# Routed layer of a decoder: rank by one comparison, gather that writes normalised transposed tokens, masked query copies, mask and residuals added in PSUM, second scale as a row

### What does this kernel compute?

```python
def _L0_ffn_ref(x, w_router, W_qkv, W_out, g1, g2, W1, W2, W3):
    scores = x @ w_router
    _, idx = jax.lax.top_k(scores, CAP)                       # CAP = 64
    x_sel = jnp.take_along_axis(x, idx[:, :, None], axis=1)
    h = rmsnorm(x_sel, g1)
    qkv = (h @ W_qkv.T).reshape(Bq, CAP, 3, H, HD)            # H = 16, HD = 8
    q, k, v = jnp.moveaxis(qkv, 2, 0)
    att = jnp.einsum('bqhd,bkhd->bhqk', q, k) / math.sqrt(HD)
    att = jnp.where(mask, -jnp.inf, att)                      # mask: causal over the slots
    att = jax.nn.softmax(att, axis=-1)
    o = jnp.einsum('bhqk,bkhd->bqhd', att, v).reshape(Bq, CAP, Dq)
    x_attn = o @ W_out.T
    h2 = rmsnorm(x_sel + x_attn, g2)
    x_ff = jax.nn.silu(h2 @ W1.T) * (h2 @ W2.T) @ W3.T
    x_proc = x_sel + x_attn + x_ff
    out = x.at[jnp.arange(Bq)[:, None], idx].set(x_proc)
    return out
...
x = _layernorm(x + _L0_ffn_ref(x, ...), axis=-1)
```

### What does the change do?

- Rank: `before` holds -2^-125 where a token is earlier and 0 elsewhere; one pass computes (score row - own score) > `before` and sums it. The score row comes from a matmul of the router weights (as equal columns) with the transposed tokens.
- Gather: `slotted` is the one-hot of the ranks times each token's rms scale (the power on GpSimd is of all tokens, asked for ahead of the ranks); a matmul of `xs[1]` with it writes the normalised tokens transposed, and the eviction multiplies by g1.
- Queries: one projection in place of a padded one for each head group; the eviction writes four copies, each with all but one head in four masked to zero. Keys likewise are one projection, used whole. The causal mask is added in PSUM by a matmul, and the row maxima are taken from PSUM.
- The residual xs is added in PSUM: the gathered tokens by `pick` matmuls, in both orientations (`xrT_bank`, `xr_bank`), and the doubled tokens (`ident2`) ahead of the scatter, one bank for each token tile; the layer norm reads those banks directly.
- Second norm: the scale is no longer applied ahead of the feed-forward. It is made into a row (diagonal matrix, ones matmul) and multiplied on to both raw products; tanh comes behind that.
- `w_routed` has 1798 columns in place of 2562.

The diff, cut to its core (lines that it removes from the TensorE, ScalarE and VectorE blocks are in the functions above and left out here):

```diff
@@ -50,6 +50,8 @@
 LN_EPS, RMS_EPS = 1e-5, 1e-6
 MAGIC = 1.5 * 2.0 ** 23
+TINY = 2.0 ** -125
 PARTS = 3
@@ -68,7 +70,7 @@
     ones = np.ones((P, P))
     i = np.arange(P)
     j = np.arange(S)
-    before = np.stack([(j[None, :] < (i[:, None] + P * t)) for t in range(TPB)], 1)
+    before = np.stack([np.where(j[None, :] < (i[:, None] + P * t), -TINY, 0.0) for t in range(TPB)], 1)
     r = np.arange(2 * CAP) % CAP
     slot = np.broadcast_to(r[None], (P, 2 * CAP))
     routed_mask = np.where(np.arange(CAP)[None, :] <= r[:, None], 0.0, NEG)
...
@@ -782,109 +789,113 @@
             pe.wait_ge(ld_wr, 16)
...
+            idle(1)
+            pe.wait_ge(xsT_ready, 2)
             ps = for_dve()
...
+            mm(ps[:, 0:S], c_router, xsT[1][:, :], start=True, stop=True).then_inc(dve_full, 1)
             idle(9)
...
+            pe.wait_ge(slotted_ready, 1)
+            ps = for_dve(hT_ready, 1)
             for k in range(TPB):
...
+                last = mm(ps[:, 0:P], xs[1][:, k, :], slotted[:, k, :], start=(k == 0), stop=(k == TPB - 1))
             last.then_inc(dve_full, 1)
...
             pe.wait_ge(hT_ready, 1)
...
+            ps = for_dve(qC_ready, 1)
+            mm(ps[:, 0:CAP], c_wq, hT[0][:, 0:CAP], start=True, stop=True).then_inc(dve_full, 1)
+            ps = for_acc(kC_ready, 1)
+            mm(ps[:, 0:CAP], c_wk, hT[0][:, 0:CAP], start=True, stop=True).then_inc(acc_full, 1)
             ps = for_dve(vC_ready, 1)
             mm(ps[:, 0:D], hT[0], c_wv, start=True, stop=True).then_inc(dve_full, 1)
...
+            pe.wait_ge(qC_ready, 1)
+            pe.wait_ge(kC_ready, 1)
+            pe.wait_ge(ident2_ready, 1)
             for r in range(2):
...
+                ps = for_act(lessC_ready, r + 1)
+                for j in range(HPG):
+                    half, par = divmod(j, 2)
+                    for n in range(2):
+                        rows = slice(ROWS * (2 * r + n), ROWS * (2 * r + n + 1))
+                        mm(ps[half * CAP:(half + 1) * CAP, n * 512 + par * CAP:n * 512 + (par + 1) * CAP],
+                           qC[rows, j, :], kC[rows, :], start=(par == 0), stop=False)
+                for n in range(2):
+                    mm(ps[:, n * 512:n * 512 + P].rearrange("p (a k) -> p a k", a=2), identb[:, :],
+                       routed_maskb[:, :].rearrange("p (o k) -> p o k", o=1).to_broadcast([P, 2, CAP]),
+                       start=False, stop=True).then_inc(scoresC_full, 1)
+            pe.wait_ge(pick_ready, 1)
+            ps = for_acc(pickT_ready, 1)
+            for k in range(TPB):
+                last = nc.tensor.transpose(ps[0:CAP, k * P:(k + 1) * P], pick[:, k, :], ident)
+            last.then_inc(acc_full, 1)
+            for r in range(2):
                 pe.wait_ge(probsC_ready, r + 1)
                 ps = for_act(probsCT_ready, r + 1)
                 for n in range(2):
                     last = nc.tensor.transpose(ps[:, n * P:(n + 1) * P], pC[:, 2 * r + n, :], ident)
                 last.then_inc(act_full, 1)
+            xrT_bank = for_acc(h2T_ready, 1)
+            for k in range(TPB):
+                mm(xrT_bank[:, 0:CAP], xs[1][:, k, :], pick[:, k, :], start=(k == 0), stop=False)
             pe.wait_ge(vC_ready, 1)
...
             pe.wait_ge(probsCT_ready, 2)
...
+            ctx_banks = [for_dve(unnormC_used, par + 1) for par in range(2)]
+            for half in range(2):
+                for i in range(HPG):
+                    n = half * HPG + i
+                    for par, ps in enumerate(ctx_banks):
+                        rows = slice(par * CAP, (par + 1) * CAP)
                         last = mm(ps[0:CAP, n * (HD + 1):(n + 1) * (HD + 1)], pCT[rows, i, half * CAP:(half + 1) * CAP],
...
+                                  vC9[rows, HPG * i + 2 * half + par, :], start=True, stop=True)
+                        if n == 2 * HPG - 1:
+                            last.then_inc(dve_full, 1)
+            xr_bank = for_dve(rms_ready, 2)
+            for k in range(TPB):
+                mm(xr_bank[0:CAP, 0:D], pick[:, k, :], xs[1][:, k, :], start=(k == 0), stop=False)
+            idle(2)
             pe.wait_ge(oC_ready, 1)
             ps = for_act(oCT_ready, 1)
             nc.tensor.transpose(ps[:, 0:CAP], oC[0][0:CAP, :], ident[0:CAP, 0:CAP]).then_inc(act_full, 1)
             idle(1)
             pe.wait_ge(oCT_ready, 1)
...
+            mm(xrT_bank[:, 0:CAP], c_wo, oCT[0][:, 0:CAP], start=False, stop=True).then_inc(acc_full, 1)
+            mm(xr_bank[0:CAP, 0:D], oCT[0][:, 0:CAP], c_wo, start=False, stop=True).then_inc(dve_full, 1)
+            pe.wait_ge(h2T_ready, 1)
+            for n, w in enumerate((c_w1, c_w2)):
+                ps = for_act(raw_ready, n + 1)
                 for c in range(FC):
                     last = mm(ps[:, c * CAP:(c + 1) * CAP], w[:, c * P:(c + 1) * P], h2T[0][:, 0:CAP],
                               start=True, stop=True)
...
+                last.then_inc(act_full, 1)
+            pe.wait_ge(diag_ready, 1)
+            ps = for_dve(gate_scaled, 1)
+            mm(ps[:, 0:CAP], ones[0:CAP, :], rms2_diag[:, :], start=True, stop=True).then_inc(dve_full, 1)
+            delta_bank = for_dve(delta_ready, 1)
+            mm(delta_bank[0:CAP, 0:D], oCT[0][:, 0:CAP], c_wo, start=True, stop=False)
+            pe.wait_ge(ident2_ready, 1)
+            y_banks = [for_dve(xs_ready, 3) for k in range(TPB)]
+            for k, ps in enumerate(y_banks):
+                mm(ps[:, 0:D], ident2[:, :], xs[1][:, k, :], start=True, stop=False)
             idle(3)
             pe.wait_ge(gate_ready, 1)
...
             for c in range(FC):
...
+                last = mm(delta_bank[0:CAP, 0:D], gate[0][:, c * CAP:(c + 1) * CAP], c_w3[:, c * P:(c + 1) * P],
+                          start=False, stop=(c == FC - 1))
             last.then_inc(dve_full, 1)
...
             pe.wait_ge(delta_ready, 1)
             pe.wait_ge(pickT_ready, 1)
...
+            for k, ps in enumerate(y_banks):
+                mm(ps[:, 0:D], pickT[0:CAP, k, :], delta[0][0:CAP, :], start=False, stop=True).then_inc(dve_full, 1)
             cut_rings(RINGS_D)
             idle(6)
             layer_T(2, 0)
...
@@ -1198,27 +1209,31 @@
             act.wait_ge(ld_wr, 16)
...
+            acc_bank = slots[RINGS_B["acc"][0]]
+            act.wait_ge(acc_full, 1)
+            copy(kC, acc_bank[:, 0:CAP]).then_inc(kC_ready, 1)
             for r in range(2):
                 act.wait_ge(lessC_ready, r + 1)
                 nc.scalar.activation(pC[:, 2 * r:2 * r + 2, :].rearrange("p i n -> p (i n)"),
                                      sC[:, 2 * r:2 * r + 2, :, :].rearrange("p i a k -> p (i a k)"), ACT.Exp, scale=SCALE)\
                     .then_inc(probsC_ready, 1)
+                if r == 0:
+                    act.wait_ge(acc_full, 2)
+                    copy(pickT[0:CAP, :, :], acc_bank[0:CAP, 0:TPB * P].rearrange("p (t n) -> p t n", t=TPB))\
+                        .then_inc(pickT_ready, 1)
             for r in range(2):
                 ps = from_pe()
                 copy(pCT[:, 2 * r:2 * r + 2, :].rearrange("p i n -> p (i n)"), ps[:, 0:2 * P]).then_inc(probsCT_ready, 1)
             ps = from_pe()
             copy(oCT[0][:, 0:CAP], ps[:, 0:CAP]).then_inc(oCT_ready, 1)
...
+            act.wait_ge(acc_full, 3)
+            nc.scalar.activation(h2T[0][:, 0:CAP], acc_bank[:, 0:CAP], ACT.Copy, scale=c_g2).then_inc(h2T_ready, 1)
+            for dst in (up, gate):
+                ps = from_pe()
+                copy(dst[0][:, 0:FC * CAP], ps[:, 0:FC * CAP]).then_inc(raw_ready, 1)
+            act.wait_ge(up_ready, 1)
+            nc.scalar.activation(up_tanh[0][:, 0:FC * CAP], up[0][:, 0:FC * CAP], ACT.Tanh, scale=0.5)\
+                .then_inc(up_tanh_ready, 1)
             layer_T(2, 0)
             ps = from_pe()
             copy(xoT[:, :], ps[:, 0:W]).then_inc(xoT_ready, 1)
...
@@ -1321,7 +1336,7 @@
                 n = B * k + b
                 for t in range(TPB):
-                    last = v.bn_stats(stats[:, n, t, :], yb[:, t, :])
+                    last = v.bn_stats(stats[:, n, t, :], yb[t])
                 link(last)
                 for t in range(TPB):
                     last = v.bn_aggr(mean_var[:, n, t, :], stats[:, n, t, :])
...
@@ -1526,97 +1541,94 @@
                 step_B(s)
...
             for k in range(TPB):
...
+                last = v.tensor_tensor_reduce(out=junk[:, k * D:(k + 1) * D], in0=xs[1][:, k, :], in1=xs[1][:, k, :],
+                                              scale=1.0, scalar=0.0, op0=ALU.mult, op1=ALU.add,
+                                              accum_out=rms[:, 0, k:k + 1])
             link(last)
...
+            v.tensor_scalar(rms[:, 0, :], rms[:, 0, :], 1.0 / D, RMS_EPS, ALU.mult, ALU.add).then_inc(rms_ready, 1)
+            v.tensor_copy(routed_maskb[:, :], routed_mask)
+            v.tensor_scalar(ident2[:, :], ident, 2.0, None, ALU.mult).then_inc(ident2_ready, 1)
```

(151 more changed lines are left out.)

87 lines of the change are left out of this document (15 added, 72 removed).

### What did one profiled run look like?

One profiled execution on the slowest core, in us unless ns is written; L12 is line 12 of the kernel. 1 busy time (PEld: TensorE's weight loads), 2 busy tenths in 40 slices (PEclk: granted clock), 3 DMA queues, 4 the chain that ended last, 5 costly groups with the idle time before them and its releaser, 6 DMA issues.

```text
span 177.3 us, 2682 instructions; the slowest of 8 cores (174.3 to 177.3 us)
## 1 busy us (share of the span) xinstructions
PE 143.9 (81%) x962; PEld 78.4 (44%) x962; DVE 94.7 (53%) x266; ACT 63.5 (36%) x125; POOL 35.3 (20%) x88
## 2 busy tenths in 40 slices
PE   7959998788299999998687878896999979898220
PEld 2645775454023443343342555454975632544110
DVE  1397596346167998846257253242784242156733
ACT  2149769316512997675100122111101102402320
POOL 0042548410224245310010100101611010010001
PEclk9995799999855999999999999999988888888755
DMA  6898111221000000000006994000000000000000
GB/s 158 257 285 304 44 63 55 52 85 63 23 0 2 0 4 0 0 4 0 0 0 224 316 308 205 0 0 0 0 0 4 0 0 0 0 0 4 2 0 15
DMA packets 2923, 10.96 MB, mean 62 GB/s; under 512 B 460, under 2 KB 1757, under 8 KB 2398
## 3 DMA queue, kind: packets, MB, share of 16 engines
q1 hardware_dynamic: 2478, 9.77, 17.0%
q10 hardware_dynamic: 432, 1.02, 2.1%
HBM read 10.33 MB, written 0.46 MB: 61 GB/s over the span
## 4 chain that ended last, share of the span: by engine, by line
PE 51%; DVE 14%; issue 13%; DMA 8%; ACT 6%; POOL 3%; SPq 2%; POOLq 0%; DVEq 0%; ACTq 0%
DMA kh_buf<-neg_dram 6%; PE bank L694 5%; PE bank L602 4%; PE bank L910 3%; PE bank L927 3%; PE bank L661 3%; PE act_ring L938 3%; PE act_ring L679 3%; PE act_ring L614 2%; PE bank L549 2%; SPq L453 2%; PE bank L514 2%; DVE maxB L1420 2%; DMA k_dram<-kh_buf 2%; POOL rstd L1776 2%
## 5 line engine op out<-in xcount | busy, mean ns | idle before, releaser
L514 PE MATMUL act_ring<-identb 128*128 128x512 bf16 x84 | 24.1, 405 | 0.0
L1420 DVE TENSOR_REDUCE maxB<-bank 128x1 f32<-128x512 f32 x32 | 19.9, 683 | 7.0 <-PE bank L661 6.8
L1776 POOL TENSOR_TENSOR rstd<-var_eps,minus_half 128x2 f32<-128x2 f32 x6 | 4.2, 697 | 64.9 <-DVE var_eps L1665 38.9
L1122 ACT ACTIVATE sp_buf<-sp_buf,neg_max 128x128 f32<-128x128 f32 (+1 forms) x32 | 12.0, 445 | 6.0 <-DVE neg_max L1399 5.9
L661 PE MATMUL bank<-kh_buf,qv_buf 64*128 64x512 bf16 x32 | 10.2, 444 | 4.6 <-DMA kh_buf<-neg_dram 3.3
L514 PEld LDWEIGHTS act_ring<-identb 128*128 128x128 bf16 x84 | 8.1, 103 | 8.5 <-issue 5.1
L514 PE MATMUL bank<-identb 128*128 128x512 bf16 x38 | 11.1, 431 | 0.0
L1391 DVE TENSOR_TENSOR sp_buf<-bank,rel_q 128x512 f32<-128x512 f32 x12 | 8.1, 684 | 3.0 <-PE bank L602 2.9
L679 PE MATMUL act_ring<-qB,kh_buf 64*128 64x256 bf16 x64 | 9.6, 270 | 0.0
L1399 DVE TENSOR_REDUCE neg_max<-sp_buf 128x2 f32<-128x512 f32 (+1 forms) x12 | 8.1, 678 | 2.5 <-POOL sp_buf L1783 2.5
L602 PE MATMUL bank<-big 32*128 32x128 f32 (+1 forms) x64 | 7.8, 375 | 2.0 <-DVE sp_buf L1391 2.0
(11 more groups left out here) (265 smaller groups left out, 263.5 us busy)
## 6 DMA issues: line engine op xcount, KB each, us to landing
big<-in_light_consts SPq DMA_DIRECT2D x1, 2596.5 KB, 12.0
early<-in_w_light SPq DMA_DIRECT2D x1, 1920.0 KB, 17.0
wr<-in_w_routed SPq DMA_DIRECT2D x1, 1281.0 KB, 15.8
early<-in_w_xattn SPq DMA_DIRECT2D x1, 837.5 KB, 8.7
cst<-in_consts ACTq DMA_DIRECT2D x1, 544.0 KB, 6.6
wf<-in_w_ffn SPq DMA_DIRECT2D x1, 520.0 KB, 13.3
we<-in_w_xa SPq DMA_DIRECT2D x1, 384.5 KB, 11.6
k_dram<-kh_buf SPq DMA_DIRECT2D x1, 384.0 KB, 3.3
```

Source lines behind the costliest of these rows:

```text
L514: mm(bank[:, 0:512].rearrange("p (k n) -> p k n", n=P), identb[:, :], identb[:, :].rearrange("p (o n) -> p o n", o=1).to_broadcast([P, 512 ...
L1122: last = nc.scalar.activation(probs[:, n % 4, k * keys:(k + 1) * keys], scores[:, n % NSC, k * keys:(k + 1) * keys], ACT.Exp, bias=neg_max ...
L1420: v.tensor_reduce(maxB[:, b, t, 2 * pair + i:2 * pair + i + 1], ps[:, :], AX.X, ALU.max)\
```

### How fast was the old version?

| | before |
|---|---|
| time, median of 3 runs (lowest to highest) | 178.87 us (178.54 to 179.07) |
| profiled execution: its time | 179.24 us |
| profiled execution: span of the slowest core | 177.3 us (cores: 174.3 to 177.3) |
| busy over the span: PE, DVE, ACT, POOL | 143.9, 94.7, 63.5, 35.3 us |
| last norm of layer 2 written (xs ready) | 92.5 us |
| last norm of the routed layer written | 121.7 us |
| in_w_light: issue to landing | 17.0 us, issued at 92.95 us |

### What was predicted before the run?

The prediction took the latency of the routed layer's chain of short, dependent steps as the bound. Gains, less about 1.25 us paid back by the feed-forward, summed to 8.4 us, giving 170.8 us, range 169.2 to 173.0.

### What happened to the run time?

The edit cost 0.69% of the run time.

| | before | changed |
|---|---|---|
| time, median of 20 runs (lowest to highest) | 179.34 us (178.03 to 182.85) | 180.26 us (178.66 to 182.12) |
| ratio to before, 95% interval | 1 | 1.0069 (1.0035 to 1.0102) |
| span of the eight cores in the profiled execution | 174.3 to 177.3 us | 174.3 to 176.6 us |
| mean granted TensorE clock of the eight cores, profiled execution | 0.881 to 0.926 | 0.820 to 0.845 |

The changed kernel is 0.7% slower. All ratios here are between fast runs, since in some runs of either kernel the cores of a die have a lower clock and the time is longer. The clocks of the last row are what stands out, and the windows of the slowest core of the changed kernel (core 4) show where the first part of the loss lies: length, then busy time (instructions) of PE, weight loads, DVE, ACT and POOL, granted clock, DMA share, GB/s.

A forecast was written before the change was run, and what follows sets the result against it.

The forecast's parts named there:

- The chain of dependent steps of the routed layer: Between the second and third layer norms (92.5 to 121.7 us), latency counts; the change saves 8.4 us altogether.
- The rank: One compare pass per token tile instead of two, no add, and an earlier score row: about 1.25 us gained.
- the way from the one-hot matrix to the normalised transposed tokens: From the pick to hT, 3.4 us of steps become one matmul and one DVE pass: about 2.4 us gained.
- the projections: Sixteen query/key matmuls and the eviction become two matmuls and a DVE pass of 0.42 us: 1.8 us gained.
- Scores and softmax: In the routed layer's attention, with the mask in PSUM: 1.0 us gained.
- the way from the context's output to W1: From oC to h2T, the second norm leaves the chain: altogether 2.3 us gained.
- The end: The y pass at the routed layer's end goes, the residuals being in PSUM: 0.9 us gained.
- The context: The attention context in the routed layer: unchanged, no gain or loss.
- The feed-forward: Raw copies, a row product, a multiply and then tanh in the routed layer: about 1.25 us more.
- The granted clock: TensorE's clock: 0.81 behind the routed layer; the sum of gains has no clock term.
- the strongest way to the other side: Fewer fillers halve the clock, doubling about 10 us of matmuls here and in the next layer's start: 180.6 us; slower 0.02.
- The layers behind: Layers after the routed one, at clock 0.81: expected to keep their durations, only earlier.

### Why was the prediction wrong?

The main cause of the measured outcome is that the rewritten layer drops most of the filler matmuls, and with them TensorE's full clock. Between the gather and the scatter the old kernel has thirty fillers and the changed one six. Between the gather and the context's end (95.6 to 104.8 us on the slowest core) the changed kernel issues none, where the old one had fifteen: six went with a wait that is gone, the other nine stood ahead of waits that are still there (for the transposed tokens, the query and key copies, the probabilities and their transposes). On every core the granted clock falls from 1.00 to 0.50 between 98 and 104 us and stays there for 13 us and more. With twelve fillers put into the waits and nothing else changed, the clock stayed at 1.00 through the routed layer and the kernel took 173.92 us, ratio to before 0.9694; without them it took 180.26 us and the ratio is 1.0069. Taking all thirty fillers out of the old kernel cost it 3.9% in the same way.

The prediction's steps, in turn:

- The chain of dependent steps of the routed layer was to lose 8.4 us. The mechanism held, the size was off: with the clock held by fillers, it lost 6.55 us (from 26.61 to 20.06). The rank (1.25 forecast, 1.16 measured), the way from the one-hot matrix to the normalised transposed tokens (2.4; 2.27) and the projections (1.8; 1.60) were close. The sixteen projections that the prediction counted are eight matmuls with two records each, which leaves its sum as it is. Scores and softmax gave 0.68 us for 1.0 and the way from the context's output to W1 1.87 for 2.3. The end gave 0.45 us for 0.9: the pass that writes y was 0.43 us long in the trace before, and no row stood for the rest.
- The context was taken as unchanged. Its matmuls are in fact issued in another order, alternating between two halves of the rows and two PSUM banks. At full clock its 32 records took 1.82 us on seven cores of the old kernel and 1.10 us with the new order (core 1 of the kernel with the twelve added fillers). Only 0.22 us of that reached the next step, and no run changes the order alone.
- The feed-forward was to give back 1.25 us of the gain, for the scale applied behind the first products. It gives back 1.70 us with the clock held. The two matmuls that put the doubled tokens into PSUM claim their banks together, and one of the banks is that of the scale's row, so both wait until that row has been multiplied in (with the clock held they start 0.14 us behind that multiply). Then three fillers stand between them and W3, which began 0.4 to 0.5 us after its operand was ready. In the changed kernel at half clock these matmuls and the fillers together took 2.47 us, and W3 began about 1.6 us after its operand was ready.
- The granted clock was taken to stay as it was; the sum has no term for it. This is the step that failed: 4.65 us of the routed layer's gain went to half clock (24.71 us without the added fillers, 20.06 with them). The fall stood as the strongest way to the other side, with the right mechanism, but "slower" was given a chance of 2%. In the forecast itself fillers only counted as something that could delay a ready matmul. That this way gave 180.6 us, close to the 180.26 measured, is in part luck. It doubled about 10 us of matmuls in this layer and at the start of the next. Measured are 4.65 us in this layer, and the clock was back at 1.00 from 116 us on five cores and from about 120 us on the others; the rest came from a gain that was 1.85 us smaller and from the layers behind. The old kernel's trace gave a warning: two of its eight cores lost the clock briefly in 106 to 114 us, and took 30.2 and 30.3 us from norm to norm where the others took 29.1. Three more lost it between 120 and 128 us.
- The layers behind were to keep their durations. They did not: on core 1 they took 2.64 us more (22.70 to 24.47, 13.88 to 14.35, 16.04 to 16.44 us), most of it at a clock of 0.81 where that core had had 1.00. Cores 0 to 4 took 2.4 to 2.6 us more and core 5 took 1.5 us more. The forecast had read 0.81 from the slowest core, and taken it as the level of all. On the two cores that had it before, little is lost: core 6 took 24.50, 13.06 and 16.44 us behind the routed layer before and 24.71, 13.07 and 16.44 us after. On core 1 the layers behind turned a gain of 1.81 us into a loss of 0.83 us. The lower clock is not that of one execution: its mean over the eight cores is 0.82 to 0.85 in each of the twenty runs of the changed kernel, and 0.89 to 0.92 in seven runs of the kernel before (the half clock of the routed layer counts in these means).

Why all eight cores are at 0.81 behind the changed layer stays open. The half clock isn't needed for it, since all eight are there with twelve fillers added too, where the clock is never lost in the routed layer. With only eight of them, all ahead of the context, four cores are at 0.81, with the old layer stripped of its fillers six, with the old kernel two (one profiled execution each). The number also differs between executions of one kernel. With the eight fillers the profiled execution has four cores with a mean clock above 0.90, the ones that ran the next layer at 1.00; the other four executions have two, two, none and two such cores. No run here tells what decides it. Nothing was tried on the next layer itself.

TensorE starts slow unless it is kept busy, says the Trainium skill, "TensorE: Matmul & The Clock Gate", section "What's actually happening": "the default state is throttled, and activity releases the throttle." The variants agree: the changed kernel fell to 0.50 in the routed layer as it is and stayed at 1.00 with twelve fillers added, on the same real work, and the old one fell to 0.50 on all cores once its fillers were gone.

### What carries over to other kernels?

- A rewrite that shortens a latency chain must carry its fillers along: after it, look at the granted clock of each stretch on each core before looking at anything else. Here a stretch at 0.50 that had been at 1.00 accounted for 4.65 us of the lost gain.
- Where a filler fits into a wait, it costs little (0.2 us for four late ones here) and spares the slowest core a fall of the clock (1.5 us). Where real work has been moved ahead of a wait, put it where its PSUM bank is free, and look whether the fillers behind it are still needed; no run here tried this.
- In a program whose time is that of the slowest of eight cores, read what each core lost, not the mean.

### What did the runs show of the hardware?

- The engine that looks busier can be the one that loses the clock. These are the windows of the slowest cores, first of the old kernel, then of the changed one:

```profile
96.00:100.00 4.00, 2.50 (x14) 1.25 (x12) 2.32 (x12) 0.38 (x1) 0.55 (x1) 1.00 1.05 349
96.00:100.00 4.00, 2.99 (x48) 2.13 (x47) 2.04 (x6) 0.53 (x2) 0.00 (x0) 1.00 0.99 340
```

The old kernel's TensorE was busy 2.50 of 4 us, in 14 records, and kept 1.00. The changed one's was busy 2.99 us, in 48 records of small matmuls, and its clock fell between 100 and 102 us. Fillers are what the first had in this stretch and the second had not.
- The level 0.81 comes and goes by pairs of cores: 6 and 7 alone in the old kernel, 0, 1, 4 and 5 with the early fillers, all but 6 and 7 in the old kernel without fillers. The Trainium skill, "TensorE: Matmul & The Clock Gate", section "Seeing it yourself", tells of a limiter that takes a whole die to this level (81.2%). In three of the profiles here two cores of a die were at 0.81 and the other two at 1.00 in the same windows, so the measurement differs, if it is the same limiter; no run here shows which it is.
- Half clock costs small matmuls most of its factor of two. From the first record to the last, the thirty-two of the context took 1.88 us for 1.10 and the twelve of W1 and W2 2.82 us for 1.45.
